# Expert tiles started from the router counts of 12 of 16 images, their write-backs interleaved with the last scatters

## The diff under test

The first 88 of the 135 tiles (12 x 8 - 8) are placed from the counts of the first 12 images, only full tiles of each expert. The other 47 are placed from all counts, while early tiles run. The last turns of the first stage are unrolled, and the first 8 tiles are interleaved with image 15's work on every engine. GpSimd issues image 14's 16 scatters, then for each t from 0 to 7 the write-back of tile t and two scatters of image 15. The LayerNorm bias matmuls and the scaling of W1 move to turns 1 and 2 of the first stage. TensorE reads W2 from `w2_all` at an expert number loaded into a register, in place of VectorE's copy, and the output buffers `YS` are 8 in place of 2.

```diff
-STEPS = TOKENS // SLOTS + 1
+SEEN = 12
+EARLY = SEEN * TILES - EXPERTS
+LATE = FFN_TILES - EARLY
...
+        def image(n):
+            return n, n // 2, n % 2
+        def at(t):
+            def ahead(k):
+                return None if t + k >= FFN_TILES else (t + k, (t + k) // RING, (t + k) % RING)
+            return ahead
...
+            sp.wait_ge(t_l0, 2 * IMAGES)
+            for p in range(2):
+                sp.wait_ge(xs_done[p], 16 * 2 * TILES * SEEN // 2)
+            for t in range(RING):
+                load_slots(at(t))
+            tile_rounds(sp, load_slots, 1, PAD_ROUND)
+            sp.wait_ge(tab_ready, 2)
+            for e in range(EXPERTS):
+                tail = sp.value_load(tail_tab[0:1, e:e + 1], min_val=0, max_val=EXPERTS * REGION - SLOTS)
+                sp.dma_start(slots_dram[ds(tail, SLOTS)].rearrange("(p j) r -> p j r", p=P),
+                             pad[:, :, :]).then_inc(pads_in, 16)
+            tile_rounds(sp, load_slots, PAD_ROUND, EARLY // RING)
+            for p in range(2):
+                sp.wait_ge(xs_done[p], 16 * 2 * TILES * IMAGES // 2)
+            sp.wait_ge(dummy_in, 16)
+            sp.wait_ge(pads_in, 16 * EXPERTS)
+            tile_rounds(sp, load_slots, EARLY // RING, ROUNDS)
...
+            def before(i):
+                if i == 3:
+                    pe.wait_ge(b1_ready, 1)
+                if i == 1:
+                    pe.wait_ge(ffn_in, 48)
+                    for e in range(EXPERTS):
+                        for c in range(CHUNKS):
+                            k = e * CHUNKS + c
+                            last = mm(PC[:, k:k + 1], w1_all[:, e, c * P:(c + 1) * P], W["ln_bT"][:, e:e + 1])
+                    last.then_inc(lnb_psum, 1)
+            turns(pe, turn_body, IMAGES + 1, before)
...
             def down(t, r, q):
                 p = q % 2
+                e = pe.value_load(e_tab[0:1, ds(t, 1)], min_val=0, max_val=EXPERTS - 1)
                 pe.wait_ge(h_ready, CHUNKS * (t + 1))
-                pe.wait_ge(w2_ready, t + 1)
-                if some(t - 1):
+                if isinstance(t, int) and 0 < t < RING:
+                    pe.wait_ge(y_ready, t)
+                elif some(t - 1):
                     pe.wait_ge(y_ready, t - 1)
+                y = PY[y_bank(t, q)]
                 for j in range(SUB):
                     for c in range(CHUNKS):
-                        last = mm(PY[p][:, j * P:(j + 1) * P], H[p][:, c, j * P:(j + 1) * P], W2C[p][:, c, :],
+                        last = mm(y[:, j * P:(j + 1) * P], H[p][:, c, j * P:(j + 1) * P],
+                                  w2_all[:, ds(e, 1), c * P:(c + 1) * P].rearrange("p o d -> p (o d)"),
                                   start=(c == 0), stop=(c == CHUNKS - 1))
                 last.then_inc(y_psum, 1)
...
+            before_last, last_image = image(IMAGES - 2), image(IMAGES - 1)
+            b_key_value(1)(*last_image)
+            c_transpose(0)(*before_last)
+            b_query_turned(*last_image)
+            b_kv_sums(*last_image)
+            c_transpose(1)(*before_last)
+            b_key_norm(*last_image)
+            b_kv_out(*last_image)
+            c_router(*before_last)
+            pe.wait_ge(tab_ready, 1)
+            rows_in(*at(0)(0))
+            b_output(*last_image)
+            c_ranks(*before_last)
+            rows_in(*at(1)(0))
+            up(*at(0)(0))
+            for t in range(3):
+                tile(at(t))
+            c_transpose(0)(*last_image)
+            rows_in(*at(5)(0))
+            up(*at(4)(0))
+            c_transpose(1)(*last_image)
+            down(*at(3)(0))
+            c_router(*last_image)
+            for t in range(4, 6):
+                tile(at(t))
+            c_ranks(*last_image)
+            for t in range(6, RING):
+                tile(at(t))
+            pe.wait_ge(rk_sb, IMAGES)
+            tile_rounds(pe, tile, 1, ROUNDS)
...
+            def before(i):
+                if i == 2:
+                    act.wait_ge(lnb_psum, 1)
+                    for e in range(EXPERTS):
+                        last = act_of(w1_all[:, e, :], w1_all[:, e, :], ACT.Copy, scale=W["ln_gT"][:, e:e + 1])
+                    last.then_inc(w1_scaled, 1)
+            turns(act, turn_body, IMAGES + 3, before)
...
+            last_image = image(IMAGES - 1)
+            act.wait_ge(tab_ready, 1)
+            rows_in(*at(0)(0))
+            c_weight_exp(*image(IMAGES - 2))
+            rows_in(*at(1)(0))
+            gelu(*at(0)(0))
+            for t in range(2):
+                tile(at(t))
+            c_normalise(*last_image)
+            tile(at(2))
+            c_transpose(0)(*last_image)
+            tile(at(3))
+            c_transpose(1)(*last_image)
+            for t in range(4, 6):
+                tile(at(t))
+            c_second_rows(*last_image)
+            for t in range(6, RING):
+                tile(at(t))
+            tile_rounds(act, tile, 1, ROUNDS)
+            c_weight_exp(*last_image)
...
+            def tiles_of(shift):
+                chain(v.tensor_tensor(ntl[:, :], base[:, :], C["region0"], ALU.subtract))
+                chain(v.tensor_scalar(ntl[:, :], ntl[:, :], 1.0 / SLOTS, shift, ALU.mult, ALU.add))
+                chain(v.tensor_scalar(ntl[:, :], ntl[:, :], NEAREST, NEAREST, ALU.add, ALU.subtract))
+            def find_tiles(low, own, width):
+                e_at, skip, number = e_of[:, 0:width], skip_of[:, 0:width], C["tile_no"][:, 0:width]
+                chain(v.tensor_tensor(avail[:, :], ntl[:, :], done[:, :], ALU.subtract))
+                chain(v.tensor_tensor(upto[:, :, :], bc(avail[:, :], EXPERTS, 1), tiles(C["upto8"], EXPERTS), ALU.mult))
+                chain(v.tensor_reduce(cum[:, :], upto[:, :, :], AX.X, ALU.add))
+                chain(v.tensor_tensor(low, bc(number, EXPERTS, 2), bc(cum[:, :], width, 1), ALU.is_ge))
+                v.tensor_reduce(e_at, low, AX.X, ALU.add)
+                chain(v.tensor_tensor(own, low, bc(avail[:, :], width, 1), ALU.mult))
+                chain(v.tensor_reduce(skip, own, AX.X, ALU.add))
+            def place_tiles(low, own, first, width):
+                e_at, skip, row = e_of[:, 0:width], skip_of[:, 0:width], row_of[:, 0:width]
+                chain(v.tensor_tensor(skip, C["tile_no"][:, 0:width], skip, ALU.subtract))
+                chain(v.tensor_tensor(low, bc(C["iota8"], width, 1), bc(e_at, EXPERTS, 2), ALU.is_equal))
+                chain(v.tensor_tensor(own, low, bc(done[:, :], width, 1), ALU.mult))
+                chain(v.tensor_reduce(row, own, AX.X, ALU.add))
+                chain(v.tensor_tensor(row, row, skip, ALU.add))
+                chain(v.tensor_reduce(avail[:, :], low.rearrange("p i e -> p e i"), AX.X, ALU.add))
+                chain(v.tensor_scalar(skip, e_at, float(REGION), None, ALU.mult))
+                chain(v.scalar_tensor_tensor(row, row, float(SLOTS), skip, ALU.mult, ALU.add))
+                v.tensor_scalar(row_tab[:, ds(first, width)], row, float(EXPERTS * REGION), None, ALU.min)
+                chain(v.tensor_scalar(e_tab[:, ds(first, width)], e_at, float(EXPERTS - 1), None, ALU.min))
+                chain(v.tensor_tensor(done[:, :], done[:, :], avail[:, :], ALU.add))
+                dv.drain().then_inc(tab_ready, 1)
+            def before(i):
+                if i == 2:
+                    dv.wait_ge(lnb_psum, 1)
+                    v.tensor_tensor(W["b1"], W["b1"], PC[:, 0:EXPERTS * CHUNKS], ALU.add).then_inc(b1_ready, 1)
+                if i == SEEN + 4:
+                    dv.wait_ge(pos_ready, SEEN)
+                    tiles_of(-0.498)
+            def after(i):
+                if i == SEEN + 4:
+                    find_tiles(behind, mine, EARLY)
+                    place_tiles(behind, mine, 0, EARLY)
+            turns(dv, turn_body, IMAGES + 2, before, after)
...
-            def down_weights(t, r, q):
-                p = q % 2
+            def y_out(t, r, q):
                 e = dv.value_load(e_tab[0:1, ds(t, 1)], min_val=0, max_val=EXPERTS - 1)
-                if some(t - 1):
-                    dv.wait_ge(y_psum, t - 1)
-                if some(t - 1):
-                    dv.wait_ge(y_ready, t - 1)
-                v.tensor_copy(W2C[p].rearrange("p c d -> p (c d)"), w2_all[:, ds(e, 1), :].rearrange("p o h -> p (o h)"))
-                v.tensor_copy(B2C[p], b2_all[:, ds(e, 1), :].rearrange("p o d -> p (o d)")).then_inc(w2_ready, 1)
-            def y_out(t, r, q):
-                p = q % 2
                 dv.wait_ge(y_psum, t + 1)
-                dv.wait_ge(w2_ready, t + 1)
-                if some(16 * SUB * (r + (q >= 2))):
-                    dv.wait_ge(y_done[(q - 2) % RING], 16 * SUB * (r + (q >= 2)))
-                v.tensor_tensor(YS[p], tiles(PY[p], SUB), bc(B2C[p], SUB, 1), ALU.add).then_inc(y_ready, 1)
-            for q in range(2):
-                up_weights(q, 0, q)
-                down_weights(q, 0, q)
+                if some(16 * SUB * r):
```

(131 more changed lines are left out.)

## What the kernel has to compute

```python
def _L1_ffn_ref(x, Wr, br, ln_g, ln_b, W1, b1, W2, b2):        # the expert block: 8 experts, top 2
    logits = xt @ Wr + br                                       # xt: 16384 tokens x 128
    top_p, top_idx = jax.lax.top_k(jax.nn.softmax(logits, axis=-1), 2)
    weights = top_p / top_p.sum(axis=-1, keepdims=True)
    xn = (xt - mu) * jax.lax.rsqrt(var + LN_EPS)
    xe = xn[None, :, :] * ln_g[:, None, :] + ln_b[:, None, :]
    h = jax.nn.gelu(jnp.einsum('end,edh->enh', xe, W1) + b1[:, None, :], approximate=False)
    y = jnp.einsum('enh,ehd->end', h, W2) + b2[:, None, :]      # 128 -> 512 -> 128
    sel = jnp.take_along_axis(jnp.transpose(y, (1, 0, 2)), top_idx[:, :, None], axis=1)
    return (weights[:, :, None] * sel).sum(axis=1)
...
x = x + _L0_conv_ref(_gn(x), wq, wk, wv)                        # linear attention over an image's positions
t = t + _L1_attn_ref(_ln_t(t), W_qkv, b_qkv, W_out, b_out)      # second attention, token by token sums
t = t + _L1_ffn_ref(_ln_t(t), Wr, br, ln_g, ln_b, W1, b1, W2, b2)
```

## The kernel as it stood

| | |
|---|---|
| median of 3 runs | 1263.22 us |
| profiled execution: time, span | 1256.86 us, 1255.0 us |
| busy in the span: PE, PEld | 1043.5 us (83%), 910.1 us (73%) |
| busy in the span: DVE, ACT, POOL | 729.0 us (58%), 726.4 us (58%), 662.5 us (53%) |
| PE busy and granted clock, 60 to 520 us | 403.77 of 460 us, 0.95 |
| PE busy and granted clock, 600 to 640 us | 22.57 of 40 us, 0.75 |
| PE busy and granted clock, 640 to 700 us | 38.18 of 60 us, 0.65 |
| PE busy and granted clock, 700 to 1140 us | 440 of 440 us, 1.00 |
| PE busy, 1190 to 1255 us | 0 |

### Its profile

How to read it: one execution, slowest core, us unless ns; L and a number is a source line. 1 busy time by engine, 2 the same in 40 slices (tenths; PEclk the granted TensorE clock), 3 DMA queues, 4 the chain that set the end, 5 groups by cost and what they waited for, 6 DMA issues and landing times.

```text
span 1255.0 us, 26550 instructions
## 1 busy us (share of the span) xinstructions
PE 1043.5 (83%) x6730; PEld 910.1 (73%) x6730; DVE 729.0 (58%) x2793; ACT 726.4 (58%) x2141; POOL 662.5 (53%) x612
## 2 busy tenths in 40 slices
PE   4588898889888988887664999999999999999700
PEld 2467777777676777775563999999999999999600
DVE  5357887867777777876441444444444444444388
ACT  1256777766676766775414555555555555555375
POOL 0012476767666666776673555555555555555400
PEclk9699999988899999999856999999999999999955
DMA  7000121112211211111113222222222222222199
GB/s 277 33 35 34 47 70 57 48 56 68 67 57 60 66 40 52 52 35 35 35 47 97 70 74 65 74 70 71 73 65 74 67 73 68 68 72 68 54 402 375
DMA packets 50452, 102.17 MB, mean 81 GB/s; under 512 B 12460, under 2 KB 30902, under 8 KB 50128
## 3 DMA queue, kind: packets, MB, share of 16 engines
q1 hardware_dynamic: 31104, 58.95, 14.4%
q0 software_dynamic: 16832, 34.12, 8.1%
q10 hardware_dynamic: 2448, 8.39, 1.6%
HBM read 57.72 MB, written 44.60 MB: 82 GB/s over the span
## 4 chain that ended last, share of the span: by engine, by line
PE 62%; issue 11%; DVE 9%; POOL 8%; ACT 4%; DMA 2%; DVEq 0%; POOLq 0%; SPq 0%; ACTq 0%
PE psum L380 58%; POOL slots_dram L1416 6%; PE psum L383 4%; ACT arena L660 4%; DMA arena<-y_dram 2%; DVE arena L1344 2%; POOL arena L1377 1%; DVE arena L1051 1%; DVE arena L1080 1%; DVE arena L1339 1%; DVE arena L1011 1%; DVE arena L1056 0%; DVE arena L1111 0%; DVE arena L1024 0%; ACT xn L660 0%
## 5 line engine op out<-in xcount | busy, mean ns | idle before, releaser
L380 PE MATMUL psum<-arena 128*128 128x128 f32 (+2 forms) x4264 | 659.3, 306 | 13.4 <-DVE arena L1025 8.4
L380 PEld LDWEIGHTS psum<-arena 128*128 128x128 f32 x4264 | 603.5, 195 | 53.5 <-DVE arena L1025 11.5
L660 ACT ACTIVATE arena<-psum 128x128 f32<-128x128 f32 (+4 forms) x647 | 273.0, 455 | 401.9 <-PE psum L383 285.7
L1459 POOL DMA_INDIRECT y_dram<-arena x270 | 271.2, 1005 | 244.4 <-DVE arena L1319 185.0
L1416 POOL DMA_INDIRECT slots_dram<-xn,pos x256 | 258.1, 1008 | 78.5 <-issue 78.2
L660 ACT ACTIVATE arena<-psum,arena 128x256 f32<-128x256 f32 x540 | 237.8, 475 | 3.8 <-PE psum L380 2.1
L1377 POOL TENSOR_TENSOR arena<-arena,m_half 128x1 f32<-128x1 f32 (+2 forms) x48 | 96.2, 2004 | 126.5 <-DVE arena L999 93.8
L1319 DVE TENSOR_TENSOR arena<-psum,arena 128x256 f32<-128x256 f32 x135 | 57.3, 425 | 156.5 <-PE psum L380 156.5
L1299 DVE COPY arena<-w_all 128x512 f32 x135 | 73.9, 547 | 92.1 <-ACT arena L660 76.4
L383 PE MATMUL psum<-cst,arena 128*128 128x128 f32 x526 | 90.1, 279 | 41.1 <-ACT arena L660 23.9
L380 PE MATMUL psum<-wkc,arena 128*128 128x256 f32 (+1 forms) x512 | 111.8, 352 | 0.0
(11 more groups left out here) (144 smaller groups left out, 976.4 us busy)
## 6 DMA issues: line engine op xcount, KB each, us to landing
arena<-slots_dram SPq DMA_DIRECT2D x135, 132.0 KB, 2.1
arena<-y_dram SPq DMA_DIRECT2D x30, 512.0 KB, 8.9
arena<-in_x SPq DMA_DIRECT2D x16, 512.0 KB, 4.4
t_all<-in_xt SPq DMA_DIRECT2D x16, 512.0 KB, 4.9
out_dram<-arena ACTq DMA_DIRECT2D x15, 512.0 KB, 6.6
y_dram<-arena POOLq DMA_INDIRECT x270, 2.4
w_all<-in_w SPq DMA_DIRECT2D x2, 2048.0 KB, 13.6
slots_dram<-xn,pos POOLq DMA_INDIRECT x256
```

Of the source, the lines that this page charges most:

```text
L380: return nc.tensor.matmul(o, lhsT, rhs, start=start, stop=stop)
L660: return nc.scalar.activation(o, i, f, **kw)
L1459: g.indirect_dma_start(y_dram, bass.IndirectOffsetOnAxis(ap=XS[q][:, j, P:P + 1].bitcast(U32), axis=0), YS[q % 2][:, j, :], None, bounds_c ...
```

## Timing with the edit

Run time went down by 1.0%.

The changed kernel takes 1251.87 us, the median of 7 runs (1247.8 to 1258.3), against 1264.32 us (7 runs, 1258.55 to 1268.67) for the kernel before. The ratio is 0.990 with a 95% interval of 0.9869 to 0.9932. Two later jobs gave 0.9909 (0.9881 to 0.9937) and 0.9897 (0.9864 to 0.9930). The change makes the kernel about 12 us faster.

What follows compares the result with a forecast made beforehand. TensorE was taken to bound the expert stage at 3.73 us a tile and to wait at the join; 28 - 3 - 13 = 12 us saved, from 1263 to 1251 us, range 1230 to 1272 us.

Steps and rivals of the forecast that it cites:

- the head start: At the join: expert tiles begin 46 us sooner, part given back, leaving 28 us, less some 3 us.
- The filling: First stage's first turns: 64 bias matmuls delay everything by about 12 us, scaling of W1 adds perhaps 1 us.
- The early tables: VectorE at the join: eight passes over 704 elements and a dozen small ones, about 9 us, nearly whole in image 15's path.
- The first expert matmul: TensorE at the join: follows image 14's ranks and image 15's output projection, near 631 us instead of 677.83 us.
- GpSimd's queue: Early expert tiles: a write-back and two scatters take 5.05 us against TensorE's 3.73 us; tile 15's rows arrive near 701 us.
- What was given back after the first tile: Expert stage: slow write-backs cut the 46 us gain to 28 us; late ranks of image 15 take some 3 us.
- The copies of W2: VectorE in the expert stage: they were not in the chain, so dropping them brings nothing.
- the register load: TensorE in the expert stage: loading the expert number and addressing matmuls by it may add 0.2 us a tile, 27 us.

## Review

### Why the prediction was right, and where its steps missed

The forecast was 1251 us, 12 us under the kernel before, and the median came out at 1251.87 us against 1264.32 us. The mechanism holds: expert tiles start early, part of the head start is given back, and work moved into the first turns costs most of its length. But the head start was 7 us smaller than its term in the sum. What made up for these 7 us was not another term: the trace that the sum was read from was 7 us faster than its kernel's median. In this part "the trace" is that of the changed kernel at 1251.73 us, against the one before at 1256.86 us.

**The main cause.** The kernel is faster because expert tiles start before the last two images are scattered. With the rest of the change kept and the start held back on every engine until image 15 was done and all scatters had landed, the kernel took 1289.99 us against 1251.62 us for the changed kernel in the same job. So the early start is worth 38.4 us, and the other parts of the change, without it, cost 28.4 us against the kernel before (1261.60 us there).

**Where the 28.4 us go.** The 64 bias matmuls cost 10.5 us (without them 1241.12 us). They stand in the filling of the pipeline, the first turns of the first stage, where other images do not yet fill TensorE's waits. The scaling of W1, moved there too, is put at 1.9 us: so much later is image 0 in the trace without the bias matmuls. The early tables on VectorE, which place the first 88 tiles, cost near 9 us: their first half worked out four times, 12.9 us more work, took 10.9 us more (1262.48 against 1251.62 us, from two jobs), and the whole table takes 10.3 us in the trace (595.00 to 605.32 us), which at that rate is 8.7 us. The late tables, which place the other 47, cost 6.9 us in the trace of the held-back start, where nothing hides them. Together that is 28.0 us. Only the first was measured by times, and the third is scaled from a measured part; the second and fourth are read from traces, and the fourth may be smaller in the changed kernel, where TensorE often waits for rows at that place anyway. With such terms the agreement to 0.4 us is closer than the runs can vouch for.

**The filling, expected to cost 12 + 1 us.** Right. TensorE was in the chain there, and 10.5 + 1.9 us came out.

**The early tables, expected to take 9 us and nearly whole in the path of image 15.** Right in kind. The table takes 10.3 us, and TensorE's wait before image 14's output projection grew from 0.83 to 11.00 us. With 12.9 us added to the table the kernel took 10.9 us more, so not quite all of it reaches the end. What I left out is the clock behind such a wait.

**The first expert matmul, expected 46 us sooner less 13 us for the filling, so 33 us.** It came 26.1 us sooner in the trace, and 23.0 and 23.1 us sooner in two other traces of the changed kernel. This step was mis-sized by 7 us or more: image 14's router starts 28.0 us later than before (641.22 against 613.25 us), not 22 us. Of the 6 us between, 1.3 us is the larger table and 1.5 us the first stage's own scatter (VectorE's add of image 13's output projection is 14.5 us late, 569.14 against 554.60 us, where 13 us were forecast). Behind the 11 us wait the granted clock averages 0.68 at 600 to 640 us, and four key and value matmuls take 2.07 us at 1.2 GHz where they take 1.13 us at 2.4 GHz. The 3 us that are left are put down to that by the rows, not by a run of its own; the same router starts at 647.45 and 647.33 us in the other two traces, so terms of 1 to 3 us are not shown.

**GpSimd's queue, expected to bring tile 15's rows near 701 us, so 714 us with the filling.** They came at 722.68 us. The rate was right, 5.11 us for each write-back with two scatters (685.47 to 690.58 us), where I had 5.05. The start was 8 us late: image 14's scatters end at 680.0 us and not 672 us, as they start 29.6 us later than before (659.28 against 629.70 us) behind the same late router. Yet GpSimd's order costs less than this looks. With the write-backs of tiles 0 to 7 issued ahead of image 15's scatters the kernel took 1246.53 us against 1249.60 us side by side; about 3 us hang on the order, and the intervals of the two overlap (0.9840 to 0.9906 and 0.9864 to 0.9930). Of the 9.9 us that TensorE waits for rows, 6.6 us are the wait for tile 8's, whose ring slot comes free with the first write-back; that wait stayed at 6.1 us in the other order.

**What was given back after the first tile, expected at 18 + 3 us.** 20.4 us by the trace, for partly other reasons. Forecast were 18 us for the slow write-backs and 3 us for late ranks of image 15. By the rows the waits for rows are 9.9 us; image 15's transposes, router and ranks take about 3 us of TensorE; its wait for a tile's W1 and b1 behind the late tables is 1.9 us; the remaining 5 to 6 us are mostly matmuls at half speed behind these waits (some 4 us) and short waits for ScalarE (1.5 us). The late tables were not in the prediction at all.

**The copies of W2, expected to bring nothing, and the register load, held to be the strongest risk (0.2 us a tile, 27 us).** The first is right and the risk did not come: alone in the kernel before, the direct read of W2, with 8 output buffers, took 1264.18 us against 1261.60 us, ratio 1.0012 (0.9987 to 1.0038). A tile takes 3.73 us either way.

**The comparison itself.** The sum was worked out on a trace of 1256.86 us and then taken off the median of 1263 us. By the traces alone the gain is 5.1 us, by the medians 12. The traced execution before was the fastest of its kernel, and the turns of its first stage were short; the turn from image 3 to image 4, say, whose code no kernel here changed, takes 33.5 us in that trace and in one of the changed kernel, 36.5 us in seven others and 35.1 us in the tenth. The kernel before with only the direct read of W2, the same code in the first stage, was traced at 1260.39 us: there the first expert matmul starts at 680.85 us and the last stage's first load at 1192.07 us, so against it the changed kernel's trace is 29.2 us ahead at the start and 9.1 us at the end. So the agreement of a sum read to 1 us from one fast trace with the median is partly luck.

### What to carry to other kernels

Starting the next stage on partial counts can hide a join, but each thing that is moved out of the join lands somewhere: here 64 matmuls that were hidden behind scatters went into the pipeline's first turns, where they cost 10.5 us of the 38.4 us won. Place such work where its engine has slack and nothing waits on it, and look at the small address tables too, since a 10 us table on the engine that feeds the chain cost near 9 us here. Count the slow clock behind each new wait of TensorE, and compare more than one trace before you believe a difference of 5 us.

### What the hardware showed

TensorE's register load and matmuls addressed by it cost nothing that can be measured: a tile takes 3.73 us with and without them, and the kernel before with them alone has a ratio of 1.0012 (0.9987 to 1.0038).

A wait costs more than its length. Before the 6.57 us wait for tile 8's rows TensorE ran at 2.4 GHz; behind it two transposes take 0.69 us in place of 0.38 us and 8 matmuls 3.62 us in place of 1.89 us, 2.0 us more in all. The Trainium skill, in "TensorE: Matmul & The Clock Gate", section "Loop structure matters more than you think", says that matmuls which follow a long wait for a DMA run cold; this trace agrees, 3.62 against 1.89 us. After the 11 us wait that ended at 606.73 us the engine came back to full speed at about 612 us (granted clock 0.98 from 612 to 622 us). It fell again at about 623 us, after waits of 0.78, 0.52 and 2.26 us, and the granted clock is 0.65 from 623 to 642 us, so in this stage one long wait and several short ones kept it slow for much of 40 us.

GpSimd issues an indirect DMA every 1.26 to 1.30 us whether it scatters rows or writes back (0.96 to 0.99 us busy and 0.30 us between two), and the rate hardly changes while TensorE, VectorE and the loads run beside it; single ones take 1.4 to 2.2 us.
